# Attention probabilities times values: one pass of 512 columns instead of two of 256

## The edit

PE weighs the values of a head in one pass over all 512 tokens, as the last group of its step, for all steps. The instructions of ACT and DVE are unchanged.

```diff
-                def weigh_values(s, half):
+                def weigh_values(s):
                     p, b, h = of(s)
-                    toks = slice(half * TOK // 2, (half + 1) * TOK // 2)
-                    pe.wait_ge(s_t.sem, s_t.at(s, 2 * half + 1))
-                    if half == 0:
-                        pe.wait_ge(s_pj.sem, s_pj.at("v", p, b, 1))
-                        pe.wait_ge(s_olo.sem, s_olo.at(s - 2))
...
+                    pe.wait_ge(s_t.sem, s_t.at(s, TPB - 1))
+                    pe.wait_ge(s_pj.sem, s_pj.at("v", p, b, 1))
+                    pe.wait_ge(s_olo.sem, s_olo.at(s - 2))
...
                     terms = [y for j in range(TPB) for y in products([x[:, j, h * D:(h + 1) * D] for x in v2],
-                                                                     [x[:, j, toks] for x in pt])]
-                    ins = matmuls(pe, b_o[s % 2][:, toks], terms)
-                    if half == 1:
-                        ins.then_inc(s_pv.sem)
+                                                                     [x[:, j, :] for x in pt])]
+                    matmuls(pe, b_o[s % 2][:, :], terms).then_inc(s_pv.sem)
...
-                    late = h == 0 and b > 0
-                    if late:
+                    if h == 0 and b > 0:
                         values(p, b)
-                    else:
-                        weigh_values(s, 0)
...
-                    if late:
-                        weigh_values(s, 0)
-                    weigh_values(s, 1)
+                    weigh_values(s)
```

More of the change, by code:

```diff
@@ L1483, in turn_probs @@
                     ins.then_inc(s_tp.sem)
-                def weigh_values(s, half):
+                def weigh_values(s):
                     p, b, h = of(s)
-                    toks = slice(half * TOK // 2, (half + 1) * TOK // 2)
-                    pe.wait_ge(s_t.sem, s_t.at(s, 2 * half + 1))
-                    if half == 0:
-                        pe.wait_ge(s_pj.sem, s_pj.at("v", p, b, 1))
-                        pe.wait_ge(s_olo.sem, s_olo.at(s - 2))
-                        if p == 0 and h == 1 and b + 1 < B:
-                            pe.wait_ge(norm.s_lo.sem, norm.s_lo.at((b + 2) * TPB - 1))
+                    pe.wait_ge(s_t.sem, s_t.at(s, TPB - 1))
+                    pe.wait_ge(s_pj.sem, s_pj.at("v", p, b, 1))
+                    pe.wait_ge(s_olo.sem, s_olo.at(s - 2))
+                    if p == 0 and h == 1 and b + 1 < B:
+                        pe.wait_ge(norm.s_lo.sem, norm.s_lo.at((b + 2) * TPB - 1))
                     terms = [y for j in range(TPB) for y in products([x[:, j, h * D:(h + 1) * D] for x in v2],
-                                                                     [x[:, j, toks] for x in pt])]
-                    ins = matmuls(pe, b_o[s % 2][:, toks], terms)
-                    if half == 1:
-                        ins.then_inc(s_pv.sem)
+                                                                     [x[:, j, :] for x in pt])]
+                    matmuls(pe, b_o[s % 2][:, :], terms).then_inc(s_pv.sem)
                 def project_out(p, b):
```

## The program it belongs to

```python
def _L0_attn_b_ref(x, ...):
    q = _mxfp4_matmul(x, wq_codes, wq_scales) + bq
    k = _mxfp4_matmul(x, wk_codes, wk_scales) + bk
    v = _mxfp4_matmul(x, wv_codes, wv_scales) + bv
    ...
    scores = jnp.einsum('bqhd,bkhd->bhqk', q, k) / jnp.sqrt(jnp.float32(HEAD_DIM))
    attn = jax.nn.softmax(scores, axis=-1)
    out = jnp.einsum('bhqk,bkhd->bqhd', attn, v).reshape(B, S, NUM_HEADS * HEAD_DIM)
    return _mxfp4_matmul(out, wo_codes, wo_scales) + bo
```

## Baseline

| what | before |
|---|---|
| time, median of 3 | 3364.13 us |
| the profiled execution: time, span | 3367.5 us, 3365.4 us |
| PE matmul busy, share | 2968.5 us, 88% |
| PE weight loads busy, share | 2487.1 us, 74% |
| DVE busy, share | 2177.9 us, 65% |
| ACT busy, share | 1468.8 us, 44% |
| granted clock from 1960 to 2860 us of the span | 0.99 to 1.00 |
| PE busy from 1960 to 2860 us | 885.6 of 900 us |

### One profiled run, no edit

The page is one execution under the profiler, slowest core; times in us unless marked ns, Lnnn a source line. Parts: engine busy times, 40 slices in busy tenths (PEclk is TensorE's granted clock), DMA queues, the critical chain, the costliest instruction groups (busy, mean ns, idle before and its releaser), DMA issues. The chain is left out here.

```text
span 3365.4 us, 48314 instructions
## 1 busy us (share of the span) xinstructions
PE 2968.5 (88%) x15501; PEld 2487.1 (74%) x15501; DVE 2177.9 (65%) x4944; ACT 1468.8 (44%) x3879; POOL 642.7 (19%) x584
## 2 busy tenths in 40 slices
PE   3888888888888888858996899999999999998999
PEld 2677667767777677746885678888888888887887
DVE  5777777777777777755433666666676666666442
ACT  4455555554555555543231444444443444433231
POOL 1233343333333433300002121010010101000000
PEclk7888888888888888868997899999999999999999
DMA  4200010001000000022002021011010201001100
GB/s 166 88 26 26 26 57 26 26 26 51 26 26 26 26 26 26 1 103 103 1 1 60 1 62 33 20 32 27 25 45 6 51 1 50 1 1 49 68 13 25
DMA packets 65032, 122.40 MB, mean 36 GB/s; under 512 B 4960, under 2 KB 38288, under 8 KB 64528
## 3 DMA queue, kind: packets, MB, share of 16 engines
q1 hardware_dynamic: 64784, 119.32, 11.1%
HBM read 98.07 MB, written 21.23 MB: 35 GB/s over the span
## 5 line engine op out<-in xcount | busy, mean ns | idle before, releaser
L1596 ACT ACTIVATE ab_prob<-bank,ab_ng 128x512 f32<-128x512 f32 x256 | 176.3, 689 | 220.8 <-DVE ab_ng L1690 217.4
L624 POOL TENSOR_SCALAR aa_prob<-aa_prob,aa_ri 128x128 f32<-128x128 f32 (+3 forms) x256 | 135.9, 544 | 672.1 <-DVE aa_ri L1141 672.1
L1602 ACT ACTIVATE ab_pt_hi<-bank 128x512 fp32r<-128x512 f32 x256 | 139.5, 596 | 188.3 <-PE bank L1482 188.1
L84 PE MATMUL bank<-ab_xt_hi,ab_w_hi 128*128 128x512 f32 x512 | 204.8, 400 | 10.4 <-DVE ab_xt_lo L154 4.5
L84 PE MATMUL bank<-ab_xt_hi,ab_w_lo 128*128 128x512 f32 x512 | 204.4, 399 | 0.0
L84 PE MATMUL bank<-ab_xt_lo,ab_w_hi 128*128 128x512 f32 x512 | 202.7, 396 | 0.0
L1704 DVE TENSOR_TENSOR ab_pt_lo<-bank,ab_pt_hi 128x512 fp32r<-128x512 f32 x256 | 164.4, 683 | 48.4 <-ACT ab_pt_hi L1602 48.2
L1154 DVE TENSOR_TENSOR aa_pt_lo<-bank,aa_pt_hi 128x128 fp32r<-128x128 f32 (+2 forms) x192 | 80.6, 420 | 163.4 <-ACT aa_pt_hi L938 163.4
L84 PE MATMUL bank<-aa_wq_hi,aa_xs 128*128 128x512 f32 x512 | 176.8, 407 | 6.8 <-issue 5.9
L84 PE MATMUL bank<-aa_pt_hi,aa_v_hi 128*128 128x512 f32 x160 | 77.3, 483 | 119.2 <-DVE aa_pt_lo L1165 84.3
L1417 POOL TENSOR_TENSOR ab_w_lo<-ab_w_raw,ab_w_hi 128x1024 fp32r<-128x1024 f32 x16 | 40.4, 2526 | 736.4 <-ACT ab_w_hi L1572 736.4
(11 more groups left out here) (251 smaller groups left out, 9556.3 us busy)
## 6 DMA issues: line engine op xcount, KB each, us to landing
aa_xs<-xt_dram SPq DMA_DIRECT2D x60, 512.0 KB, 3.2
w_dram<-wt_a SPq DMA_DIRECT2D x1, 8448.0 KB, 23.4
wt_b<-w_dram SPq DMA_DIRECT2D x9, 768.0 KB, 10.4
qz_raw<-in_w SPq DMA_DIRECT2D x2, 2816.0 KB, 18.7
g_x_res<-in_hidden_states SPq DMA_DIRECT2D x4, 1024.0 KB, 9.2
aa_wq_raw<-in_Wq SPq DMA_DIRECT2D x4, 1024.0 KB, 7.1
aa_wo_raw<-in_Wo SPq DMA_DIRECT2D x4, 1024.0 KB, 7.5
ab_w_raw<-in_wq_codes SPq DMA_DIRECT2D x8, 512.0 KB, 3.5
```

What stands on the lines that cost most here:

```text
L84: ins = pe.matmul(out, lhs, rhs, start=fresh and n == 0, stop=n == len(terms) - 1, skip_group_check=True)
L624: po.tensor_scalar(prob[:, h, 0:wide(s)], prob[:, h, 0:wide(s)], ri[:, h:h + 1], 1.0, ALU.mult, ALU.mult).then_inc(s_norm.sem)
L1596: ac.activation(prob[:, t % 2, :], b_sc[t % 2][:, :], ACT.Exp, bias=ng[:, t:t + 1], scale=SCALE, accum_out=rs[:, t:t + 1]).then_inc(s_exp.sem)
L1602: ac.activation(pt[0][:, :, t * P:(t + 1) * P], b_t[t % 2][:, :].rearrange("p (j t) -> p j t", j=TPB), ACT.Copy).then_inc(s_thi.sem)
```

## On the chip

The edit cost 0.91% of the run time.

The kernel with the change took 3395.33 us, median of four runs (3392.13 to 3397.55), where the kernel before took 3364.14 us. The ratio is 1.0091, 95% interval 1.0074 to 1.0109: about 31 us slower. The profiled execution took 3397.55 us, its span is 3395.6 us.

What follows compares the result with a forecast made beforehand. The prediction took PE to bound the second attention. It summed 3364 + 11 (40 ordinary steps) + 14 (24 late steps) = 3389 us, put the likeliest at 3387 us for possible catching up, range 3371 to 3400 us.

Steps and rivals of the forecast that it cites:

- PE bounds the second attention at full clock: From 1960 to 2860 us PE is busy 885.6 of 900 us; the change gains saved PE work less added waits.
- the wide pass saves 0.12 us a step: Weighing: twelve matmuls of 512 columns take 2.75 us, twenty-four of 256 take 2.87; 8 us saved over 64 steps.
- the 40 ordinary steps pay 0.28 us: Without the first half, PE waits for the last softmax tiles and low keys: net 0.28 us a step, 11 us.
- the sum had 1.74: Ordinary step: PE is free at 2707.93, and after waits in the transposes the scores start near 2709.67.
- the 24 late steps pay 0.6 us: Uncovered low copies of the last tiles: PE waits 0.7 us, saves 0.12, so 0.6 us a step, 14 us.
- the 0.3 us put down to the copies of the values: Late steps: value copies stand ahead on ACT and DVE, estimated at 0.3 us more before the low tiles end.
- DVE and ACT may catch up: In some steps these engines may catch up, so the likeliest time was put at 3387 us instead of 3389.
- the forecast's way to a faster kernel: Engines behind the softmax run 0.45 us ahead, waits vanish, 8 us saved remain: 3356 us; chance of over 0.2% faster 0.07.

Runs made afterwards that it cites:

- second profile of the changed kernel: The whole change run once more against the kernel before, with nothing else altered: 3396.48 us, ratio 1.0078.

## Looking back

### Why the prediction was right

The forecast was slower, 3387 us in a range of 3371 to 3400 us; the kernel took 3395.33 us.

The main cause of the outcome is the order and the one wait for all four tiles, not the width of the matmuls: half of the weighing had filled the time in which PE waits for the softmax (in the 40 ordinary steps) or for the low copies of the last transposed tiles (in the 24 late steps), and one pass that needs all four tiles can fill neither. Moving the two halves of 256 columns to the end of the step, with no wide matmul, lengthened a pass of eight steps from 153.10 to 155.03 us; PE's waits for normalised probabilities, from 1960 to 2860 us, rose from 2.7 to 27.1 us. With the first half computed once more in its old place, as extra work of 1.44 us, those waits were gone and an ordinary step grew by 0.94 us only. The wide pass in the 24 late steps alone lengthened a pass by 1.15 us. The whole change lengthened it by 3.08 us, and with two narrow passes in place of the wide one, behind the same order and wait, a pass was 3.74 us longer than before.

*That PE bounds the second attention at full clock, so the change is worth saved stream less new waits:* right. PE's busy time from 1960 to 2860 us fell from 885.6 to 877.5 us at a granted clock of 0.99.

*That the wide pass saves 0.12 us a step, 8 us in all:* the sign was right, the size was not. With the change's order and wait kept and only the width undone, the weighing took 2.85 instead of 2.78 us, 0.07 us a step, and a pass 0.65 us more. The forecast had 2.87 and 2.75 us, from starts read at 0.12 and 0.23 us: each sum is off by about 1%, and that is nearly half of their difference. The Trainium skill, "TensorE: Matmul & The Clock Gate", section "Back-to-back issue gap", states for a matmul on its own a gap of columns / 2.4 GHz + 2.5 ns at the full clock, and 131 ns at 512 columns for a stream of weight loads and matmuls. By the first the gaps are 109 and 216 ns, and twelve wide matmuls save an estimated 30 ns over twenty-four narrow ones. The traces, with 2.85 us / 24 = 119 ns and 2.78 us / 12 = 232 ns, have longer gaps than the first, by far longer ones than the second, and a larger saving; they agree with the first that doubling the columns buys almost nothing here.

*That the 40 ordinary steps pay 0.28 us, 11 us in all:* this is the term that was mis-sized. They paid 0.44 us, 8.77 against 8.33 us, or 17 us at 39 steps (the last step is told below). The waits themselves came where they were put: the scores started 1.73 us behind the key projection, where the sum had 1.74, right after the low keys. What was mis-sized is the work behind them. The six score matmuls took 1.50 us, where six starts of 0.23 us had been counted, 1.38 us, because the first takes 0.33 us to the next start; and the weighing took 2.78 instead of 2.75. The longer first start is not the wait's doing. A step of the kernel before, where the scores follow the transposes without a wait, has 0.32 us there:

```profile
2710.16 0.48 PE L84 MATMUL bank<-ab_k_hi,ab_q_hi 128*128 128x512 f32 x1
2710.48 0.39 PE L84 MATMUL bank<-ab_k_lo,ab_q_hi 128*128 128x512 f32 x1
```

*That the 24 late steps pay 0.6 us, 14 us in all:* the sum was right, 0.57 us, and by luck, as two errors cancel. The forecast had a wait of 0.7 us less a saving of 0.12 us. The wait was 0.51 us: transposes and scores filled 2.26 us and not 2.15, and the low tiles ended 2.71 us after the transposes began (in one such step after the change from 2595.86 to 2598.57) and not 2.85, so the 0.3 us put down to the copies of the values were too much. And the weighing saved nothing, it took 0.06 us more, as its first matmul behind the wait took 0.34 us to the next start. When these steps alone got the wide pass, the scores with the wait and the weighing took 1.98 and 2.90 us instead of 1.47 and 2.84, the same as in the whole change.

*That DVE and ACT may catch up, which took 2 us off the sum:* in the ordinary steps they did not; the waits are the same in nearly all of them, and the forecast's way to a faster kernel, on which the waits vanish, did not come about. What gave time back is something else: each of the passes 1 to 6 of the kernel before had a stall of 0.4 to 1.0 us that the kernel after does not show, so that a pass lost 3.08 us and not the 3.9 us of its steps.

One loss was not foreseen. The very last step has no next head whose projection and scores could stand between. It took 3.2 us more after the change, 14.58 instead of 11.36 us up to the output projection; with the halves moved but kept apart it took 11.37 us, and with two narrow passes behind the one wait for all tiles 14.80 us, so the one wait makes this loss and not the width. The timeline of the kernel after there:

```profile
3111.07 0.40 PE L84 MATMUL bank<-ab_k_hi,ab_q_lo 128*128 128x512 f32 x1
3114.28 1.97 PE L1482 MATMUL bank<-g_ident,ab_prob 128*128 128x128 f32 x8 [2.81 <-DVE ab_prob L1689]
3117.66 0.79 PE L84 MATMUL bank<-ab_pt_hi,ab_v_hi 128*128 128x512 f32 x1 [1.41 <-DVE ab_pt_lo L1695]
3118.26 0.63 PE L84 MATMUL bank<-ab_pt_lo,ab_v_hi 128*128 128x512 f32 x1
3118.68 0.63 PE L84 MATMUL bank<-ab_pt_hi,ab_v_lo 128*128 128x512 f32 x1
```

In total the trace after is longer than the one before by 18.5 us in passes 1 to 6, 7.1 us in the last and 6.1 us in the first; 1.2 us came back ahead of the first step's output and 0.2 us behind the last step's; the spans differ by 30.2 us. By its steps the first pass should have lost about 3.5 us (four ordinary and three late ones); it differs from run to run (it was 3.8 us longer than before in the second profile of the changed kernel), and the rest of its 6.1 us is not explained.

### What to carry to other kernels

A half that looks like needless splitting may be the filler of a wait. Before two pieces are joined, look at what each covers: the joined piece can start only when the last input of both is there, and the piece that could have started early leaves its slot empty. Where PE already starts a matmul every 119 ns at 256 columns and every 232 ns at 512, joining saves 0.07 us a step, and one uncovered copy of a tile, the 0.51 us of wait in a late step, takes seven times that.

### What the runs showed of the hardware

The clock fell in the last step, in which PE waits long twice. It stood still between the last scores, which ended at about 3111.5, and 3114.28, and for another 1.41 us ahead of the weighing at 3117.66. The windows view of the kernel after, granted clock third from the end:

```profile
3114.30:3117.60 3.30, 1.95 (x8) 1.46 (x8) 2.03 (x4) 1.21 (x3) 0.00 (x0) 0.50 0.00 0
3117.70:3120.30 2.60, 2.60 (x6) 2.11 (x7) 0.00 (x0) 0.00 (x0) 0.00 (x0) 0.50 0.00 0
3120.40:3123.60 3.20, 1.66 (x7) 1.05 (x5) 0.75 (x1) 0.69 (x1) 0.00 (x0) 0.97 0.00 0
```

At 0.50, the level of 1.2 GHz, the wide matmuls started 0.43 us apart (3118.26 to 3118.68) instead of 0.23 us; six such starts cost about 1.2 us. The kernel before, whose first half breaks the gaps, ran the same step at 1.00, and so did the kernel with the halves moved but kept apart, though PE stood still in it for about 2.4 us between scores and transposes; there the first half fills the second gap. Their last steps, before first:

```profile
3080.00:3092.00 12.00, 9.17 (x63) 7.39 (x61) 8.38 (x20) 6.47 (x14) 0.00 (x0) 1.00 0.00 0
```

```profile
3098.00:3110.00 12.00, 7.75 (x50) 6.15 (x49) 7.41 (x16) 5.22 (x10) 0.00 (x0) 1.00 0.00 0
```

In the second profile of the changed kernel the clock was still 1.00 from 3112 to 3115 us, over the first gap, and 0.50 from 3118 to 3121 us. With two narrow passes behind the one wait it was 0.50 there too. So the drop came in the runs that have both long gaps, once by the end of the first and once later; what it takes is not shown. The Trainium skill, "TensorE: Matmul & The Clock Gate", section "What's actually happening", says that the clock has these two levels and follows how busy PE has recently been; the trace agrees, with 0.50 behind the gap and 0.97 after six matmuls in a row. The gaps of up to 0.5 us in the ordinary steps left the clock at 0.99.

Behind a wait for the low tiles the weighing's second matmul starts about 0.1 us later than in a stream: 0.34 instead of 0.23 us after the first at 512 columns (late steps after the change), and 0.22 instead of 0.12 us at 256 columns (ordinary steps before it). The scores show 0.32 us there behind the transposes without any wait, and 0.33 us with one, so for them the wait adds next to nothing.
